# Neighbour maximum of a graph layer on one NeuronCore: level 0 gathered from two float32r parts, with its one-hots made by ScalarE

### Which function is being tuned?

```python
h = jnp.maximum(_layernorm(x, axis=-1), 0.0)          # x: (8, 1024, 128) float32
mask = adj != 0                                       # adj: (8, 1024, 1024), about 0.4% ones
pri = -jnp.arange(N, dtype=jnp.float32)
scores = jnp.where(mask, pri, neg_inf)
vals, idx = jax.lax.top_k(scores, S)                  # S = 25: the first 25 neighbours of a node
valid = vals > neg_inf
feats = jax.vmap(lambda x, i: x[i])(h, idx)
feats = jnp.where(valid[..., None], feats, neg_inf)
agg = feats.max(axis=2)
agg = jnp.where((mask.sum(axis=-1) <= S)[..., None], jnp.maximum(agg, 0.0), agg)
out = x + relu(concatenate([h, agg], axis=-1) @ W + b)
```

### What does the change do?

Level 0 gets one-hots of its own, `pick_first`, in float32r (four bytes). From the second group on, ScalarE makes them from PSUM with a Relu whose bias is 1 - MARK, right before it evicts the same two chunks to `rank`. For that the code is turned round: a neighbour of rank r now has MARK - r, so that only rank 0 is left above zero. The gather of level 0 takes two float32r parts of h (`hhalf`): ScalarE casts the first, GpSimd subtracts for the second. Level 1 to 3 keep the three bf16 parts. VectorE makes `pick_second` alone for the low tiles (in the first group also `pick_first`). One `zero_one` of ScalarE moves behind `select`, the last pair of `number` moves from tile 6 to tile 7, and x has seven buffers instead of eight.

```diff
+F32R = mybir.dt.float32r
+HALVES = 2
-    XB = 8
+    XB = 7
-        pick_low = sb("pick_low", [P, PAIR, NQ, GN], BF16)
+        pick_first = sb("pick_first", [P, NQ, GN], F32R)
+        pick_second = sb("pick_second", [P, NQ, GN], BF16)
+        hhalf = sb("hhalf", [P, 2, NQ, HALVES, C], F32R)
...
 # GpSimd: constants, a new subtraction, and the count of the last row
-            for t in (tri_rank, tri_cut):
-                g_.affine_select(out=t[:], in_=t[:], compare_op=ALU.is_ge, fill=1.0, base=0,
+            for t, v in ((tri_rank, -1.0), (tri_cut, 1.0)):
+                g_.affine_select(out=t[:], in_=t[:], compare_op=ALU.is_ge, fill=v, base=0,
                                  pattern=[[-1, P]], channel_multiplier=1).then_inc(consts, 1)
+            g_.memset(mark_neg[:], 1.0 - MARK).then_inc(consts, 1)
...
+            def low_half(g):
+                pool.wait_ge(half_act, g + 1)
+                two = hhalf[:, (g // 2) % 2, HQ * (g % 2):HQ * (g % 2 + 1), :, :]
+                g_.tensor_tensor(two[:, :, 1, :], h32[:, g % 2, :, :], two[:, :, 0, :].bitcast(F32),
+                                 ALU.subtract).then_inc(half_pool, 1)
...
-                g_.tensor_scalar(above[:], last_row[:], MARK, 1.0 - MARK, ALU.is_ge, ALU.mult).then_inc(counting, 1)
+                g_.tensor_scalar(above[:], last_row[:], 1.0, 1.0 + MARK, ALU.is_ge, ALU.mult).then_inc(counting, 1)
-                g_.tensor_tensor(in_chunk[:], last_row[:], above[:], ALU.add).then_inc(counting, 1)
+                g_.tensor_tensor(in_chunk[:], above[:], last_row[:], ALU.subtract).then_inc(counting, 1)
...
                 if k + 2 < G:
+                    low_half(k + 2)
                     rest_of_h(k + 2)
...
 # ScalarE
             def ranks(g, i):
                 act.wait_ge(prefix_done, NQ * g + PAIR * (i + 1))
+                wait(act, got_done, TILES * (g - 1) + PAIR * (i + 1))
+                nc.scalar.activation(pick_first[:, PAIR * i:PAIR * (i + 1), :], prefix[:], ACT.Relu, bias=mark_neg[:, 0:1]).then_inc(first_done, PAIR)
                 wait(act, high_done, HIGHS * (g - 1))
                 wait(act, rows_in, 32 * (g - 1))
                 nc.scalar.copy(rank[:, g % 2, PAIR * i:PAIR * (i + 1), :], prefix[:]).then_inc(rank_done, PAIR)
...
+            def high_half(g):
+                act.wait_ge(h_done, NT * (g + 1))
+                wait(act, agg_done, g - 2)
+                nc.scalar.copy(hhalf[:, (g // 2) % 2, HQ * (g % 2):HQ * (g % 2 + 1), 0, :], h32[:, g % 2, :, :]).then_inc(half_act, 1)
...
-                if k + 3 < G:
-                    zero_one(k + 3, 1)
                 if k + 1 < G:
                     ranks(k + 1, 3)
                 select(k)
                 if k + 2 < G:
                     normalise(k + 2)
+                    high_half(k + 2)
                     first_part(k + 2)
                 if k + 3 < G:
+                    zero_one(k + 3, 1)
                     zero_one(k + 3, 2)
...
 # TensorE
             def gather_low(k, q):
                 if q % HQ == 0:
+                    pe.wait_ge(half_pool, k - k % 2 + q // HQ + 1)
                     pe.wait_ge(split_pool, 2 * (k - k % 2 + q // HQ + 1))
                 free_tile(k, q)
-                for level in range(PAIR):
-                    if q % HQ == 0:
-                        pe.wait_ge(low_done, LOWS * k + 2 * (q // HQ) + level + 1)
-                    made = add_chunk(k, got[q % 2][:, level, :], q, pick_low, level, True, True)
+                pe.wait_ge(first_done, NQ * k + q + 1)
+                for half in range(HALVES):
+                    nc.tensor.matmul(got[q % 2][:, 0, :], hhalf[:, (k // 2) % 2, q, half, :], pick_first[:, q, :],
+                                     start=(half == 0), stop=(half == HALVES - 1))
+                if q % HQ == 0:
+                    pe.wait_ge(second_done, 2 * k + q // HQ + 1)
+                for part in range(PARTS):
+                    made = nc.tensor.matmul(got[q % 2][:, 1, :], hpart[:, (k // 2) % 2, q, part, :], pick_second[:, q, :],
+                                            start=(part == 0), stop=(part == PARTS - 1))
                 made.then_inc(got_done, 1)
...
-                number_at = (1, 3, 5, 6) if k > 0 else (4, 5, 6, 7)
+                number_at = (1, 3, 5, 7) if k > 0 else (4, 5, 6, 7)
...
 # VectorE
+            def first_picks(half):
+                dve.wait_ge(rank_done, HQ * (half + 1))
+                dve.wait_ge(rank_dve, HQ // 2 * (half + 1))
+                v.tensor_scalar(pick_first[:, HQ * half:HQ * (half + 1), :], rank[:, 0, HQ * half:HQ * (half + 1), :],
+                                MARK, None, ALU.is_equal).then_inc(first_done, HQ)
...
-                v.tensor_scalar(pick_low[:, level, HQ * half:HQ * (half + 1), :], rank[:, g % 2, HQ * half:HQ * (half + 1), :],
-                                MARK + level, None, ALU.is_equal).then_inc(low_done, 1)
+                v.tensor_scalar(pick_second[:, HQ * half:HQ * (half + 1), :], rank[:, g % 2, HQ * half:HQ * (half + 1), :],
+                                MARK - 1, None, ALU.is_equal).then_inc(second_done, 1)
...
                     if i == 7:
                         last_picks(k, 2)
-                        if k + 1 < G:
-                            low_picks(k + 1, 0, 0)
                     if i == 8:
                         last_picks(k, 3)
                         if k + 1 < G:
-                            low_picks(k + 1, 0, 1)
+                            second_picks(k + 1, 0)
                     if i == 9 and k + 1 < G:
-                        low_picks(k + 1, 1, 0)
-                        low_picks(k + 1, 1, 1)
+                        second_picks(k + 1, 1)
```

More of the change, by code:

```diff
@@ L113, in gnn_layer @@
         keep_neg = sb("keep_neg", [P, 1], F32)
+        mark_neg = sb("mark_neg", [P, 1], F32)
         long_i = sb("long_i", [1, 2], I32)
@@ L158, in gnn_layer @@
         rank_dve = sem("rank_dve")
-        low_done = sem("low_done")
+        first_done = sem("first_done")
+        second_done = sem("second_done")
+        half_act = sem("half_act")
+        half_pool = sem("half_pool")
         high_done = sem("high_done")
@@ L200, in gnn_layer @@
         COUNT_OPS = 4
-        LOWS = 4
         HIGHS = 2 + HALF
-        CONSTS = 11
+        CONSTS = 12
         block = ctx.enter_context(nc.Block())
@@ L331, in _ @@
                              pattern=[[NT, HALF]], channel_multiplier=-1).then_inc(consts, 1)
-            g_.iota(level_neg[:], pattern=[[-1, P + 1]], base=-int(MARK), channel_multiplier=0,
+            g_.iota(level_neg[:], pattern=[[1, P + 1]], base=-int(MARK), channel_multiplier=0,
                     allow_small_or_imprecise_dtypes=True).then_inc(consts, 1)
@@ L401, in make_keys @@
                 g_.tensor_tensor(by_half(keys), by_half(keys), of_pair, ALU.add).then_inc(key_step, 1)
+            low_half(0)
             rest_of_h(0)
             third_part(0)
+            low_half(1)
             rest_of_h(1)
@@ L553, in _ @@
             normalise(0)
+            high_half(0)
             first_part(0)
@@ L560, in _ @@
             normalise(1)
+            high_half(1)
             first_part(1)
@@ L623, in number @@
                     pe.wait_ge(rank_done, NQ * g + q - q % PAIR)
+                    wait(pe, first_done, NQ * g + q - q % PAIR)
                     pe.wait_ge(rank_dve, HQ)
@@ L826, in scale_bias, with second_picks @@
                 v.scalar_tensor_tensor(nmr[:], mv[:, :, 0], -1.0, rstd[:], ALU.mult, ALU.mult).then_inc(ln, 1)
-            def low_picks(g, half, level):
+            def first_picks(half):
[3 more added lines that the diff above has]
+                                MARK, None, ALU.is_equal).then_inc(first_done, HQ)
+            def second_picks(g, half):
                 dve.wait_ge(rank_done, NQ * g + HQ * (half + 1))
@@ L842, in high_picks @@
                 v.tensor_scalar(pick_high[:, 0, HQ * half:HQ * (half + 1), :], rank[:, g % 2, HQ * half:HQ * (half + 1), :],
-                                MARK + PAIR, None, ALU.is_equal).then_inc(high_done, 1)
+                                MARK - PAIR, None, ALU.is_equal).then_inc(high_done, 1)
             def last_picks(g, r):
@@ L872, in count_of_chunks @@
                 wait(dve, high_done, HIGHS * g)
-                v.tensor_scalar(third_level[:], small[:, SHUT:SHUT + HALF], -CLOSED, MARK + STATIC - 1, ALU.mult, ALU.add).then_inc(levels_done, 1)
+                v.tensor_scalar(third_level[:], small[:, SHUT:SHUT + HALF], -CLOSED, MARK - STATIC + 1, ALU.mult, ALU.add).then_inc(levels_done, 1)
             def sort_keys(g):
@@ L944, in _ @@
             for half in range(2):
-                for level in range(PAIR):
-                    low_picks(0, half, level)
+                first_picks(half)
+                second_picks(0, half)
             for k in range(G):
```

### Where does the old version spend its time?

The page is one execution under the profiler, slowest core; times in us unless marked ns, Lnnn a source line. Parts: engine busy times, 40 slices in busy tenths (PEclk is TensorE's granted clock), DMA queues, the critical chain, the costliest instruction groups (busy, mean ns, idle before and its releaser), DMA issues.

```text
span 503.2 us, 8411 instructions
## 1 busy us (share of the span) xinstructions
PE 449.2 (89%) x2155; PEld 211.7 (42%) x2205; DVE 381.4 (76%) x660; ACT 289.7 (58%) x542; POOL 151.1 (30%) x269
## 2 busy tenths in 40 slices
PE   0566999999979889998998989989999999999984
PEld 0122454444435335453443534435454545454532
DVE  1544788898968848988687887868889888888762
ACT  5754848483775766556676675776464664331140
POOL 2232333332313203332332333203433343332201
PEclk9986999999999979999999999999999999999999
DMA  8999562848317234542544536345554040000000
GB/s 248 320 284 271 145 215 59 210 86 210 76 31 231 44 82 171 114 180 44 162 121 61 203 44 210 85 67 187 108 187 85 21 84 24 2 22 2 21 1 21
DMA packets 94402, 59.59 MB, mean 118 GB/s; under 512 B 69521, under 2 KB 86162, under 8 KB 94354
## 3 DMA queue, kind: packets, MB, share of 16 engines
q1 hardware_dynamic: 94354, 59.00, 44.9%
HBM read 37.88 MB, written 4.19 MB: 84 GB/s over the span
## 4 chain that ended last, share of the span: by engine, by line
PE 69%; issue 10%; DVE 8%; DMA 4%; ACT 4%; ACTq 2%; POOL 1%; SPq 1%; DVEq 1%; POOLq 0%
PE got L687 51%; PE prefix L632 6%; DVE acc L904 6%; PE misc L756 3%; PE misc L757 3%; PE prefix L728 2%; DMA last_row<-rank 2%; DMA adj_i<-in_adj_dram 2%; PE misc L741 1%; ACT off_by L530 1%; PE misc L752 1%; ACT adj_a L434 1%; DVE pick_low L834 1%; PE small L641 1%; DVE acc L918 1%
## 5 line engine op out<-in xcount | busy, mean ns | idle before, releaser
L904 DVE TENSOR_TENSOR acc<-acc,got 128x1024 f32<-128x1024 f32 x176 | 213.9, 1215 | 68.5 <-PE got L687 66.4
L687 PE MATMUL got<-pick_low,hpart 128*128 128x512 bf16 x746 | 187.6, 386 | 8.6 <-POOL hpart L348 4.4
L687 PE MATMUL got<-pick_high,hpart 128*128 128x512 bf16 x757 | 171.1, 381 | 0.7
L687 PEld LDWEIGHTS got<-pick_low,hpart 128*128 128x128 bf16 x768 | 73.4, 99 | 98.3 <-issue 10.9
L687 PEld LDWEIGHTS got<-pick_high,hpart 128*128 128x128 bf16 x768 | 75.3, 98 | 92.3 <-issue 4.0
L447 ACT CAST rank<-prefix 128x1024 bf16<-128x1024 f32 x60 | 60.4, 1007 | 60.4 <-PE prefix L632 45.6
L434 ACT ACTIVATE adj_a<-adj_i 128x1024 bf16<-128x1024 uint32 x64 | 67.0, 1047 | 0.8 <-DMA adj_i<-in_adj_dram 0.5
L370 POOL TENSOR_SCALAR above<-last_row 16x256 bf16<-16x256 bf16 x16 | 18.1, 1128 | 132.2 <-DMA last_row<-rank 132.2
L834 DVE TENSOR_SCALAR pick_low<-rank 128x2048 bf16<-128x2048 bf16 x64 | 53.2, 853 | 0.0
L348 POOL TENSOR_TENSOR hpart<-hrest,hpart 128x512 bf16<-128x512 f32 x16 | 18.5, 1158 | 101.9 <-ACT hpart L472 101.9
L632 PE MATMUL prefix<-maskT,tri_rank 128*128 128x512 bf16 x127 | 40.9, 401 | 5.2 <-DMA maskT<-adj_a 3.1
(11 more groups left out here) (85 smaller groups left out, 385.8 us busy)
## 6 DMA issues: line engine op xcount, KB each, us to landing
adj_i<-in_adj_dram SPq DMA_DIRECT2D x15, 2048.0 KB, 8.3
out_dram<-y SPq DMA_DIRECT2D x16, 256.0 KB, 2.4
xs<-in_x_dram SPq DMA_DIRECT2D x14, 256.0 KB, 3.1
adj_i<-in_adj_dram SPq DMA_DIRECT2D x4, 512.0 KB, 6.6
maskT<-adj_a SPq DMA_TRANSPOSE x64, 3.2
xs<-in_x_dram SPq DMA_DIRECT2D x1, 512.0 KB, 9.2
last_row<-rank SPq DMA_DIRECT2D x32, 4.0 KB, 1.7
w_t<-in_L_gnn_W_dram SPq DMA_DIRECT2D x1, 128.0 KB
```

Source lines behind the costliest of these rows:

```text
L687: made = nc.tensor.matmul(bank, hpart[:, (k // 2) % 2, chunk, part, :], pick[:, level, chunk, :], start=(first and part == 0), stop=(last ...
L904: v.tensor_tensor(acc[:, k % 2, :, :], acc[:, k % 2, :, :], got[i % 2][:], ALU.max).then_inc(max_done, 1)
```

### How long did it take before?

| | before |
|---|---|
| time, median of 3 (us) | 505.23 (504.2 to 506.18) |
| the profiled execution's own time, and its span (us) | 505.19, 503.2 |
| PE busy (TensorE matmul) | 449.2 us, 89% |
| DVE busy (VectorE) | 381.4 us, 76% |
| ACT busy (ScalarE) | 289.7 us, 58% |
| POOL busy (GpSimd) | 151.1 us, 30% |
| chain that ended last, by engine | PE 69%, issue 10%, DVE 8%, DMA 4%, ACT 4% |
| the same, its longest lines | PE got L687 51%, PE prefix L632 6%, DVE acc L904 6% |
| mean granted TensorE clock, share of full speed | 0.978 |

### Faster or slower?

Change in run time: +1.3%.

| | before | after |
|---|---|---|
| time, median (us) | 504.85 (504.2 to 506.18, 4 runs) | 511.62 (509.81 to 513.0, 4 runs) |
| ratio, 95% interval | 1 | 1.0129 (1.0086 to 1.0172) |
| span of the profiled execution (us) | 503.2 | 508.1 |
| PE, DVE, ACT, POOL busy (us) | 449.2, 381.4, 289.7, 151.1 | 444.7, 349.9, 357.4, 171.5 |
| mean granted TensorE clock | 0.978 | 0.965 |

What follows compares the result with a forecast made beforehand. The prediction took TensorE to set the pace where the change acts, its chain running through VectorE's gathers and maxima. From 505.2 us it took 24 for shorter tiles and added 12 for heavy groups and 2 at the start: 495 us, range 486 to 508.

Steps and rivals of the forecast that it cites:

- 24 us saved by shorter tiles: Low tiles on TensorE: one of six matmuls removed, 0.215 us each in seven tiles, 1.5 us a group, 24 us in all.
- 12 us in the groups with items: Six groups with several items: zero_one, cast and later eviction, some 3 us, exceed ScalarE's slack and stall TensorE, 2 us each.
- 2 us at the start: Start of the kernel: VectorE writes four-byte one-hots in front of the first gather, adding 2 us.
- the boundary of the heavy groups: Boundary of groups with several items: ScalarE's copy starting the next group had no idle time at one, 1.77 us at the next.
- tile 0 gives nothing: First low tile: five matmuls take 1.08 us, under VectorE's 1.215 us maximum of the group before, so no saving.
- The price of a float32r matmul: Level 0 gather on TensorE: a float32r matmul of 512 columns likely costs what a bf16 one does, 0.215 us.
- The feared way to the other side: Low tiles: float32r takes two passes, a tile costs seven matmuls instead of six, 532 us; chance of slower overall 0.2.

### Why was the prediction wrong?

The forecast was 495 us, faster; measured were 511.6 us against 504.9, 1.3% slower. Its sum was 24 us saved by shorter tiles, less 12 us in the groups with items (chunks with more than four neighbours of a node), less 2 us at the start. The 24 us are what failed: with all items left out of both kernels the change gained 4.55 us, the items then cost 11 us more than before, and that leaves the 6.8 us of loss.

- **Main cause, not in the sum: VectorE's in-order queue came late in the low tiles.** ScalarE does two PSUM reads (1.11 and 1.00 us) where it did one, so it reaches the small standard deviation of the group after next later. VectorE stood still for it 0.75 us in nearly every group (13.0 us in 14 waits, before 3.5 us in 2), its maximum came late, and TensorE waited in front of the eighth tile. With the standard deviation alone moved ahead of a 1.07 us operation, and nothing added or removed, the kernel took 501.0 us, 0.9899 of before (0.9859 to 0.9939), 10.6 us less than the change as made. Of these, 5.6 us are the 0.3 to 0.7 us by which ten groups shortened: that is the wait. Another 4.9 us came in two groups with items where the clock stayed up this time; that the move did this is not shown.

- **The step that failed: the saving of a whole bf16 matmul, 0.215 us, in seven tiles of every group ("7 x 0.215 = 1.5 us a group, 24 us in all"), with what ScalarE adds charged at the boundary of the heavy groups only.** A group of few items gained 0.35 us, not 1.5. The traces divide the rest: 0.39 us, as the two float32r matmuls cost 0.055 us a tile more than two bf16 ones; 0.16 us, as two tiles saved 0.08 us less each behind a wait and behind small matmuls; and 0.61 us, the difference between 25.9 and 25.3 us a group, by the late standard deviation. With it moved, a group gained 0.97 us. That tile 0 gives nothing was right: it lies under the last maximum of the group before. With all items left out of both kernels, where only this part of the sum acts, the change gained 4.55 us (465.6 to 461.05), where the sum had 22.

- **The price of a float32r matmul was nearly right.** Two of 512 columns took 0.46 to 0.47 us in the chain, 0.235 each, as against 0.215 for bf16; a low tile fell from 1.29 to 1.13 us. That is 0.16 and not 0.215 us a tile, 7 x 0.055 x 16 = 6 us less than forecast. Where TensorE had waited before the pair, it took 0.73 us, 0.27 more, where six bf16 matmuls took 0.18 more (1.47 us); the difference fits the weight loads, 190 against 98 ns. The feared way to the other side, two passes each and 532 us, did not come. With level 0 put back to three bf16 parts the kernel took 521.9 us, so the float32r gather is worth 10.3 us as built. (The Trainium skill, page "FP8 and Floating Point Precision", section "TensorE Precision Notes", has full float32 in four passes and a reduced form that reads the four bytes and truncates, without naming float32r; the chain agrees on the four passes, 0.22 us for 128 columns.)

- **The groups with items cost what was forecast, but by another way; the size was luck.** Forecast were 12 us, as six heavy groups of 2 us each by stalls on ScalarE; measured, by the items' cost in either kernel (39.7 and 50.6 us), 11 us. Only the four groups with four or five items became longer (by 0.5 to 3.3 us). TensorE's waits inside the items rose by 3.7 us, from 16.1 us (12.6 on VectorE, 2.7 on ScalarE, 0.8 on neither) to 19.8 us (10.6 and 9.2). Nearly all the rest goes with the clock: from 60 to 495 us its missing share times its length is 3.5 us before and 10.2 us after, an estimate of what half clock cost. In one group with four items two holes of 1.80 and 2.17 us (before 1.59 and 1.13) went with half clock, and twelve matmuls took 4.53 us in place of 2.75. That the holes made the clock fall was not isolated: in another such group equal holes (1.60 and 1.08 us) were followed by half clock in the change as made and not with the standard deviation moved. Giving the last two chunks' one-hots to VectorE left the time at 511.6 us, but the items did not begin earlier by it, so it does not tell what their late start costs.

- **The start** was put at 2 us. The first group's end moved from 64.1 to 64.3 us with items and from 63.3 to 65.6 us without; this was not looked into.

- **Not tested:** the counting of the last two chunks moved one tile later, the moved conversion of the mask and the seven buffers for x. A group of few items shows no cost of them: its gain with the standard deviation moved, 0.97 us, is what the tiles save (five of 0.16 and two of 0.08 us). In the groups with items the later count may be part of the loss.

- VectorE has two comparisons less to do (381.4 to 349.9 us busy), but in the changed kernel it was late by a wait, not by work. When VectorE made all level 0 one-hots and ScalarE none, the kernel took 509.0 us: the standard deviation came in time, but a 0.45 us comparison took 0.99 us beside GpSimd's addition, and TensorE waited in the same place.

### What carries over to other kernels?

When TensorE's tiles are shortened, list every instruction of the consumer's in-order queue between two tiles with what it waits for; here a 0.3 us operation of a third engine, placed behind a 1 us one, cost 0.61 of the 0.97 us that the matmuls saved in a group. Before an engine that looks idle (58% here) gets more work, find the small results that others wait for in its queue and place them ahead of the new work. And read the granted clock group by group before a difference is put down to waits: here half clock, which came behind some holes in TensorE's work and not behind equal ones, cost more by estimate (6.7 us more than in the kernel before) than the added waits (3.7 us). Last, when a run moves work to make something begin earlier, read from its trace whether it did.

### What did the runs show of the hardware?

- A float32r matmul of 128x128 by 512 columns advanced the chain by 0.235 us, bf16 by 0.215; its weight load took 190 ns (median) against 98 ns. After a wait, the pair took 0.73 us and not 0.46, and right behind small matmuls 0.66 us.
- VectorE's comparison of 128x2048 bf16 took 0.69 us where undisturbed with bf16 out, and 1.22 us with float32r out; ScalarE's Relu with bias out of PSUM took 1.11 us with either output type, a plain cast of the same size 1.00 us.
- One comparison of 128x1024 on VectorE took 0.45 us alone, 0.99 us and 1.60 us where GpSimd's addition of 1.26 us ran beside it; both ended 0.3 us after the addition. The Trainium skill, page "SBUF — State Buffer", section "Who interferes with whom", says that VectorE and GpSimd have one shared port pair, held as an exclusive lock; the two comparisons that end behind the addition fit that. Which of the two began first in the 1.60 us case is not sure: the records lie 0.06 us apart. VectorE's maxima out of PSUM stayed at 1.22 us beside the same addition.
- The granted clock went to its lower level in groups with holes of 1.1 to 2.2 us in TensorE's work, but not in all: after holes of 1.60 and 1.08 us it was at half (0.50) in one kernel, and it stayed up (1.00) after 1.59 and 1.08 us in another.
